# Two chained convolutions with a maximum bound: half-precision x and h stored without pads between the images

## The diff under test

x16 and h16 lose the 16 pad elements that stood before each image's 512 columns (and their clears at the start). Without a zero on either side, a shifted view can't run past an image's edge. So the centre tap comes first, over all 512 columns, and starts the accumulation; the two outer taps read 511 columns and add to 511 columns of the output, displaced by one.

```diff
-        x16 = sb("x16", [128, 16 + XG * 4 * PITCH], F16)
-        h16 = sb("h16", [128, HC, TW], F16)
-        zero = h16[:, 0, 16:16 + W]
+        x16 = sb("x16", [128, XG, 4, W], F16)
+        h16 = sb("h16", [128, HC, 2, W], F16)
+        zero = h16[:, 0, 0, :]
...
     def quad_x(quad):
-
-        at = 16 + quad.n % XG * 4 * PITCH
-        return x16[:, at:at + 4 * PITCH].rearrange("p (i w) -> p i w", w=PITCH)[:, :, 0:W]
-
+        return x16[:, quad.n % XG, :, :]
...
-                for at in range(0, TW, PITCH):
-                    nc.gpsimd.memset(h16[:, :, at:at + 16], 0.0)
-                for at in range(0, 16 + XG * 4 * PITCH, PITCH):
-                    nc.gpsimd.memset(x16[:, at:at + 16], 0.0)
...
-            z, to = bank(P1, u.s), data(h16, u.k % HC)
+            z, to = bank(P1, u.s), h16[:, u.k % HC, :, :]
...
+        OUT = (slice(1, W), slice(0, W), slice(0, W - 1))
+        IN = (slice(0, W - 1), slice(0, W), slice(1, W))
+
         def own(rows, to, P, w, src, k, done=None):
...
-            mm = nc.tensor.matmul(P[to, :], w[rows, k, :], src[rows, k:k + W], start=k == 0, stop=False,
+            mm = nc.tensor.matmul(P[to, OUT[k]], w[rows, k, :], src[rows, IN[k]], start=k == 1, stop=False,
...
-            mm = nc.tensor.matmul(P[to, :], w[rows, k, :], src[rows, k:k + W], start=False, stop=k == 2,
+            mm = nc.tensor.matmul(P[to, OUT[k]], w[rows, k, :], src[rows, IN[k]], start=False, stop=k == 2,
...
-            mm = nc.tensor.matmul(P[to, :], w[rows, :], src[rows, 1:1 + W], start=False, stop=True,
+            mm = nc.tensor.matmul(P[to, :], w[rows, :], src[rows, :], start=False, stop=True,
...
         def taps_of(quad, image):
-            at = 15 + (quad.n % XG * 4 + image) * PITCH
-            return x16[:, at:at + W + 2]
+            return x16[:, quad.n % XG, image, :]
...
-                h_a, h_b = (h16[:, v.k % HC, 15 + i * PITCH:15 + i * PITCH + W + 2] for i in range(2))
-                nh_a, nh_b = (h16[:, (v.k + 2) % HC, 15 + i * PITCH:15 + i * PITCH + W + 2] for i in range(2))
+                h_a, h_b = (h16[:, v.k % HC, i, :] for i in range(2))
+                nh_a, nh_b = (h16[:, (v.k + 2) % HC, i, :] for i in range(2))
...
-            for k in range(3):
+            for k in (1, 0, 2):
                 end = k == 2
                 own(UPPER, LOW, ya, c2[:, :, OWN_A], h_a, k, done=own_a if end and u is None else None)
...
-            for k in range(3):
+            for k in (1, 0, 2):
                 end = k == 2
                 own(UPPER, LOW, yb, c2t[:, :, OWN_B], h_b, k, done=own_b if end and u is None else None)
```

## The program it belongs to

```python
# x: (16, 16, 512, 512) f32; both convolutions 3x3, 16 -> 16 channels, zero padding 1
out = relu(conv2d_same(x, w1, b1))
x = conv2d_same(out, w2, b2) + x
# second layer, on that x
x_left = pad(x[..., :W - 1], left by 1)
xc = x - x_left
In_max = abs(xc).max()                 # one number over all images and rows
x1 = part_quant1(xc, In_max, 8)        # its step is a power of two taken from In_max
...                                    # 8x8 blocks of image 0 are fitted or kept: rr
return rr + x_left                     # rr of image 0 is added to every image
```

## Where the time went without the edit

| what | value |
|---|---|
| time, three runs | 2158.29 us median (2096.26 to 2299.68) |
| profiled execution, its own time | 2097.25 us |
| its span, slowest core | 2095.0 us (cores 2081.7 to 2095.0) |
| TensorE matmul, busy | 1923.9 us (92%) |
| VectorE, busy | 1630.4 us (78%) |
| GpSimd, busy | 1418.7 us (68%) |
| ScalarE, busy | 1351.7 us (65%) |
| mean granted TensorE clock, 8 cores | 0.966 to 0.972 |

### One profiled run, no edit

How to read it: one execution, slowest core, us unless ns; L and a number is a source line. 1 busy time by engine, 2 the same in 40 slices (tenths; PEclk the granted TensorE clock), 3 DMA queues, 4 the chain that set the end, 5 groups by cost and what they waited for, 6 DMA issues and landing times.

```text
span 2095.0 us, 63527 instructions; the slowest of 8 cores (2081.7 to 2095.0 us)
## 1 busy us (share of the span) xinstructions
PE 1923.9 (92%) x28140; PEld 1077.4 (51%) x28140; DVE 1630.4 (78%) x1005; ACT 1351.7 (65%) x1316; POOL 1418.7 (68%) x887
## 2 busy tenths in 40 slices
PE   6998896786699999999999999999999999999996
PEld 4876342332247875433345886444445876444442
DVE  4554799989975678998885767888885667888886
ACT  4443574665585454876787543788888544788885
POOL 3221485776675666887786665888887565788885
PEclk8999997988899999999999999999999999999998
DMA  4579584556543687999982577766772577777771
GB/s 90 136 172 137 101 124 76 85 92 102 98 76 101 168 181 173 209 212 188 209 141 47 156 191 171 135 103 103 106 106 46 145 184 174 124 106 103 104 103 24
DMA packets 196042, 267.26 MB, mean 128 GB/s; under 512 B 29970, under 2 KB 154930, under 8 KB 195762
## 3 DMA queue, kind: packets, MB, share of 16 engines
q0 software_dynamic: 120384, 119.55, 40.0%
q1 hardware_dynamic: 74392, 143.50, 25.8%
q10 hardware_dynamic: 986, 0.08, 0.0%
HBM read 315.70 MB, written 57.17 MB: 178 GB/s over the span
## 4 chain that ended last, share of the span: by engine, by line
PE 63%; DVE 10%; issue 10%; POOL 8%; DMA 4%; SPq 2%; ACT 2%; POOLq 0%; ACTq 0%; DVEq 0%
PE P L978 26%; PE P L987 17%; PE P L948 6%; PE P L952 5%; PE P L950 5%; PE P L996 4%; POOL xl_a L716 3%; POOL ot_a L728 3%; DVE most_d_a L1281 3%; POOL early_a L747 2%; DVE most_x_a L1273 2%; DMA d_scratch<-diff_a 2%; DVE st_a L1104 2%; DMA xt_a<-in_x 2%; DMA h_a<-h_a 1%
## 5 line engine op out<-in xcount | busy, mean ns | idle before, releaser
L747 POOL TENSOR_TENSOR early_a<-y_a 128x1024 f16<-128x1024 f16 x448 | 855.2, 1910 | 282.0 <-ACT y_a L866 215.9
L978 PE MATMUL P<-h_a,w_a 64*64 64x512 f16 x5376 | 683.8, 386 | 81.5 <-ACT y_a L866 76.9
L978 PE MATMUL P<-x_a,w_a 64*64 64x512 f16 x5472 | 696.1, 386 | 9.3 <-issue 9.3
L860 ACT ACTIVATE h_a<-P,bias 128x1024 f16<-128x1024 f32 x400 | 445.2, 1113 | 276.1 <-PE P L987 273.4
L1281 DVE TENSOR_REDUCE most_d_a<-early_a 128x1 f32<-128x2048 f16 x224 | 511.4, 2283 | 113.9 <-POOL early_a L747 113.4
L1273 DVE TENSOR_REDUCE most_x_a<-x_a 128x1 f32<-128x2048 f16 x228 | 518.7, 2276 | 0.5
L866 ACT ACTIVATE y_a<-P,bias2w_a 128x1024 f16<-128x1024 f32 x448 | 498.8, 1113 | 15.3 <-POOL early_a L747 13.0
L978 PEld LDWEIGHTS P<-h_a,w_a 64*64 64x64 f16 x5376 | 265.6, 107 | 456.2 <-issue 286.3
L987 PE MATMUL P<-h_a,w_a 64*32 64x512 f16 x5376 | 462.4, 384 | 2.0 <-issue 2.0
L996 PE MATMUL P<-x_a,w_a 64*32 64x512 f16 x3584 | 438.7, 385 | 4.6 <-issue 4.6
L987 PE MATMUL P<-x_a,w_a 64*32 64x512 f16 x5424 | 381.9, 380 | 8.9 <-issue 6.0
(11 more groups left out here) (123 smaller groups left out, 2095.1 us busy)
## 6 DMA issues: line engine op xcount, KB each, us to landing
x_a<-in_x POOLq DMA_DIRECT2D x228, 512.0 KB, 6.4
out<-ot_a SPq DMA_DIRECT2D x80, 512.0 KB, 4.5
xt_a<-in_x SPq DMA_DIRECT2D x80, 384.0 KB, 4.8
rt_a<-rr_scratch SPq DMA_DIRECT2D x80, 192.0 KB, 3.7
xt_a<-in_x SPq DMA_DIRECT2D x160, 64.0 KB, 4.5
y_scratch<-yt_a SPq DMA_DIRECT2D x20, 512.0 KB, 4.9
ot_a<-y_scratch SPq DMA_DIRECT2D x20, 512.0 KB, 6.1
h_a<-h_a SPq DMA_DIRECT2D x72, 132.0 KB, 3.3
```

Source lines behind the costliest of these rows:

```text
L747: nc.gpsimd.tensor_tensor(out=d16[:, u.m % DC, :, :], in0=y[:, :, 1:W + 1], in1=y[:, :, 0:W], op=ALU.subtract).then_inc(bd_done, 1)
L860: nc.scalar.activation(to, z, ACT.Relu, bias=p.bias1[:, 2:3]).then_inc(bh_done, 1)
L978: mm = nc.tensor.matmul(P[to, :], w[rows, k, :], src[rows, k:k + W], start=k == 0, stop=False, skip_group_check=True)
```

## Expected

The prediction took TensorE to bound the later sweeps and VectorE the first; from 2097 us it subtracted 1.5 for narrower taps and 4 for lighter transfers, about 2091 us, range 2065 to 2116.

## On the chip

Slower: a run takes 0.78% more time than it did.

| | before | changed |
|---|---|---|
| time, 8 executions each | 2104.89 us median (2095.71 to 2299.68) | 2118.22 us median (2113.22 to 2252.37) |
| ratio, changed to before | 1 | 1.0078, 95% interval 1.005 to 1.0107 |
| profiled execution, its own time | 2097.25 us | 2114.22 us |
| its span, slowest core | 2095.0 us | 2112.4 us (cores 2085.5 to 2112.4) |

The changed kernel is slower by 0.78%, some 16 us.

A forecast was written before the change was run, and what follows sets the result against it.

The forecast's parts named there:

- credit of 4 us: x loads: 128 x 4 pieces of 1 KB become 128 of 4 KB, relieving DMA in later sweeps; 4 us faster.
- TensorE sets the pace in the later sweeps: Later sweeps: TensorE bounds each step at 2.94 us, 14 rounds of 0.21 us; it loses only 11 us in two late windows.
- 511 instead of 512 columns save 3 ns a step: The 32 outer-tap matmuls of 56 per step: one column in 512 less, 0.11% of 2.94 us, 1.5 us over 456 steps.
- the order of the taps costs nothing: Sweep matmuls: putting the centre tap first adds no time, since the same weights are loaded.
- The way to slower: Outer-tap rounds slowed by 1 KB image spacing or shifted outputs: 16 ns on 8 rounds, 342 steps, 44 us, giving 2141 us.
- the three outcomes named: Whole kernel: faster by over 2% chance 0.1, within 2% chance 0.8, slower by over 2% chance 0.1.

## Afterwards

### Why the prediction was wrong

**The main cause of the outcome, 1.0078 of the time before, is the size of the pieces in which x is loaded.** Without pads a load of four images merges into 128 pieces of 4 KB. With nothing but the 1 KB pieces put back the kernel took 0.9999 of the time before (0.9968 to 1.003); with 2 KB pieces 1.0014 (1.0004 to 1.0025); with 4 KB pieces and GpSimd slowed to its old time per load about 1.007, in two executions. The x loads gain by it: they land in 5.8 us (6.1 and 6.2 in the two other kernels with 4 KB pieces) instead of 6.4, at 34.8 instead of 40.0% of the DMA engines' time. But a piece holds an engine for 324 ns instead of 98, and the other queues' transfers land later. Of the loads of rr_scratch in the second sweep, which the final adds there wait for, one in ten took over 8.4 us to land before, 8.6 with 1 KB pieces put back, 9.7 with 2 KB and 10.3 with 4 KB (all cores, one execution each).

The Trainium skill, "DMA: Bandwidth & Descriptors", section "Queues, rings and completion order", says that each DMA engine serves its queues in turn, a whole packet at a time. If a packet holds about as many pieces as before, larger pieces take by that rule a larger share of each round from the other queues; the runs agree in direction, 1.0014 at 2 KB and 1.0078 at 4 KB, while the turns themselves, and what a packet holds, are in no record here.

Step by step:

- *Merging 1 KB into 4 KB pieces relieves the DMA engines; credit of 4 us.* This is the step that failed. The merge and the relief came as forecast (32832 packets, 34.8%). The credit had the wrong sign: 16 us were lost in its place. In the second sweep VectorE also makes final adds, whose operands (y_scratch and rr_scratch) come from HBM on another queue, and VectorE waits for them: 13.0 us a core before, 14.5 with 1 KB pieces put back, 26.1 with 2 KB, 33.5 with 4 KB. Behind that wait GpSimd waits for VectorE's maxima (14.4, 11.6, 30.7 and 43.8 us a core in the same order), and TensorE in turn for x and for ScalarE to move its second result, y16, out (none before, then 0.8, 1.7 and 8.4). With 2 KB pieces most of the longer wait still ends in slack of the other engines, with 4 KB it reaches TensorE. With the adds spread over one in 5 steps instead of one in 4 the changed kernel fell from 1.0078 (1.005 to 1.0107) to 1.0029 (1.0013 to 1.0045), and TensorE's waits for x and y16 in that sweep are gone; the kernel before stayed at 0.9999 (0.9979 to 1.0019). So about 0.5 of the 0.78% goes through these adds.

- *What else shares the engines was left out of the sum*, instructions above all. In the third and fourth sweep, which have no such adds, TensorE stalls (distances of over 0.5 us from one matmul's start to the next, less the usual 0.215 us, the ends of the sweeps left out) are together 2.7 us a core before, 2.8 with 1 KB pieces put back, 4.3 with 2 KB and 7.1 with 4 KB; with 4 KB pieces and the adds spread, or GpSimd slowed, they are 6.1. The fourth sweep alone has 0.6, 0.9, 1.5 and 3.3, and goes from 305.3 to 308.3 us. In the changed kernel 62 of 65 such stalls stop between 1.15 and 1.65 us after a 16 KB piece of instructions has landed, and before the change 31 of 31, while such pieces come some 5.5 us apart. That instructions came late is read from the traces; no run was made on it. The pieces of instructions themselves took no longer (median 947 ns before, 945 after, fourth sweep), so if they came late, they started late. The growth from 2.7 to 7.1 us would be, as an estimate, 0.2 of the 0.3% that is left with the adds spread. The rest, in the stretches between the sweeps among others (169.2 us each before, 170.1 after, means of the cores), stays unplaced.

- *TensorE sets the pace in the later sweeps at 2.94 us a step, 14 rounds of 0.21 us, and loses only 11 us in 200.* Wrong for the second sweep, where these numbers were read. 2.94 us is an average over stalls. The median distance from step to step is 2.58 us in every sweep of the kernel before, and the third sweep runs at it with hardly a break:

```profile
1350.00:1550.00 200.00, 200.00 (x4342) 86.83 (x4342) 173.28 (x79) 167.03 (x165) 174.51 (x117) 1.00 0.68 104
```

  4342 matmuls at 56 a step are 77.5 steps in 200 us, at a granted clock of 1.00 all through: 12 rounds of 0.215 us a step. 68 such steps need 175 us, where TensorE showed 189 busy in 200. The matmuls overlap and their ends are modelled, so the busy share hides lost pace; the count of instructions shows it. In the second sweep of the kernel before, TensorE's stalls are 17.6 us a core, and 126 of the 140 stop 1.15 to 1.65 us after a 16 KB piece of instructions has landed, while the DMA engines are at 0.95 and 0.98. So by this reading transfers on other queues already cost TensorE time there before the change, and the prediction took the stage for one with room. These stalls did not grow in that sweep (16.4 us a core before, 14.2 changed); what grew there are the waits behind the adds.

- *511 instead of 512 columns save 3 ns a step, and the order of the taps costs nothing.* Right: 2.581 to 2.577 us.

- *The way to slower would be images exactly 1 KB apart or the shifted outputs, 16 ns a round.* Slower it was, but not by this mechanism: in the changed kernel itself, with both, a step takes 2.577 us, and with the 1 KB pieces put back the kernel took 0.9999 of the time before.

2118.22 us were measured where 2091 were forecast. That the time stayed within 2%, the likeliest of the three outcomes named, came from a loss that was small and not from the credit.

### What to carry to other kernels

Before crediting a lighter queue, list what else runs on the same DMA engines and who waits for it: here a bulk stream that is loaded well ahead gained nothing for the kernel from larger pieces, and transfers with little slack paid for them. Read the pace of a stage from the count of its instructions per time, set against a stage of the same work without the suspected limit, and not from the busy share. Where a layout change makes pieces merge, a stride that keeps them apart tests the merge by itself.

### What the runs showed of the hardware that was not expected

The same bytes in four times larger pieces took less of the DMA engines' time (40.0 to 34.8% for the queue of the x loads), GpSimd's issue of a load fell from 783 to 570 ns, and a load landed in 5.8 to 6.2 instead of 6.4 us, while the kernel got slower by 0.78%.

A long run of matmuls without a wait can stall beside the fetch of its own instructions: in the fourth sweep of the changed kernel TensorE sat idle for 1.46 us between two matmuls of one group, with no semaphore between them, and went on 1.47 us after a 16384-byte piece of the instruction queue had landed. The Trainium skill, "Runtime: NRT & Kernel Launch", section "Instruction fetch mechanics", says that the cost of crossing the boundary of a 16 KiB block of instructions is mostly hidden. The trace agrees on the size of a piece. Stalls of this kind took 3.3 us a core in the fourth sweep with 4 KB pieces of x beside them, against 0.6 us before, and 16.4 us in the second sweep of the kernel before; that they are fetches which were not hidden is the reading of the traces, not tested by a run.
